# Multi-head queries: projected once in fp32, split once, and spread by fp16 0/1 matrices

## What was changed

Each stream's queries are projected once in fp32 (`q0`, `q1`, `q2`, 128 columns in `wp`). ScalarE takes the high fp16 half with its bias, VectorE the low one. TensorE then spreads both to the four stacked groups by eight fp16 products with 0/1 matrices. ScalarE copies the first two groups to `qs`, and VectorE the other two. The prologue casts the 0/1 matrices (128x1024) to fp16. The second expert product is fp32 in both kernels; the diff doesn't touch it.

```diff
-            def project_queries(m, s):
+            def spread_queries(m, s):
+                pe.wait_ge(k.q_lo[s], m + 1)
                 for g in range(G):
-                    cols = slice((G * m + g) * P, (G * m + g + 1) * P)
-                    last = mm(stacked_bank(s, g), k.wq[:, cols], part(k.xT, s), True, True)
+                    for c in range(2):
+                        last = mm(stacked_bank(s, g), k.spread_q[:, c, g, :], toks(k.qh[:, c], s), c == 0, c == 1)
                 last.then_inc(k.bank_filled[s], 1)
...
             for s in STREAMS:
                 pe.wait_ge(k.lo_done[s], split("k1"))
                 pe.wait_ge(k.base_done[s], 1)
-                project_queries(0, s)
+                project("q0", k.xT, bank_s(s)[:, 0:ST], s)
+            for s in STREAMS:
+                spread_queries(0, s)
             experts("queries0")
...
-            def mask_queries(m, s):
+            def queries_hi(m, s):
+                act.wait_ge(k.bank_filled[s], filled(f"p{m}"))
+                bank, dst = bank_s(s)[:, 0:ST], toks(k.qh[:, 0], s)
+                if m == 0:
+                    i = nc.scalar.copy(dst, bank)
+                else:
+                    i = nc.scalar.activation(dst, bank, ACT.Identity, bias=k.col(f"q{m}"))
+                i.then_inc(k.q_hi[s], 1)
+
+            def stack_queries(m, s):
                 act.wait_ge(k.bank_filled[s], filled(f"q{m}"))
-                for g in range(G):
-                    c = G * (m - 1) + g
-                    bias = 0.0 if m == 0 else k.qcol_lo[:, c:c + 1]
-                    nc.scalar.activation(k.q_lo[s][:, g, :], stacked_bank(s, g), ACT.Identity, scale=k.const("is_lo"),
-                                         bias=bias).then_inc(k.q_masked[s], 1)
+                nc.scalar.copy(toks(k.qs[:, 0:2], s), halves(bank_s(s))).then_inc(k.stack_q[s], 1)
...
+            def queries_lo(m, s):
+                dve.wait_ge(k.q_hi[s], m + 1)
+                bank, hi, dst = bank_s(s)[:, 0:ST], toks(k.qh[:, 0], s), toks(k.qh[:, 1], s)
+                if m == 0:
+                    i = V.tensor_tensor(dst, bank, hi, ALU.subtract)
+                else:
+                    i = V.scalar_tensor_tensor(dst, bank, k.col(f"q{m}"), hi, ALU.add, ALU.subtract)
+                i.then_inc(k.q_lo[s], 1)
+
             def stack_queries(m, s):
-                for g in range(G):
-                    if g % 2 == 0:
-                        dve.wait_ge(k.q_masked[s], G * m + g + 2)
-                    dst, bank, hi = toks(k.qs[:, g], s), stacked_bank(s, g), k.q_lo[s][:, g, :]
-                    if m == 0:
-                        i = V.tensor_tensor(dst, bank, hi, ALU.subtract)
-                    else:
-                        c = QCOL + G * (m - 1) + g
-                        i = V.scalar_tensor_tensor(dst, bank, k.cols[:, c:c + 1], hi, ALU.add, ALU.subtract)
-                    i.then_inc(k.stack_q[s], 1)
+                dve.wait_ge(k.bank_filled[s], filled(f"q{m}"))
+                V.tensor_copy(toks(k.qs[:, 2:4], s), halves(bank_t(s))).then_inc(k.stack_q[s], 1)
...
                 nc.scalar.copy(k.wg[:, 0, :], st_wg).then_inc(k.w_hi, 1)
+                nc.scalar.copy(k.spread_q[:].rearrange("p l g m -> p (l g m)"), st_spread)
...
+def _spread():
+    out = np.zeros((P, 2, G, P), np.float32)
+    for g in range(G):
+        for o in range(P):
+            feature = (4 * g + o // (4 * HD)) * HD + o // 4 % HD
+            out[feature, o % 4 // 2, g, o] = 1.0
+    return out.reshape(P, 2 * G * P)
```

More of the change, by code:

```diff
@@ L56 @@
 EPS = 1e-5
[L59 to L64, removed]
+WEIGHTS = ["q0", "k0", "q1", "k1", "v1", "o1", "rq", "rk", "rqs", "rks", "rv", "ro",
+           "q2", "k2", "v2", "o2", "fq", "fk", "fv", "fo"]
+COLS = ["k1", "v1", "k2", "v2", "fq", "fk", "q1", "q2"]
+B1COL = len(COLS)
 ROWS = {"o1": (0, 128), "o2": (128, 128), "fo": (256, 128), "fv": (384, 128), "bg": (512, 8), "abg": (520, 3)}
@@ L69 @@
 CONSTS = {"ident": (0, 128), "mean": (128, 128), "causal": (256, 64), "block": (320, 128),
-          "cos": (448, 64), "sin": (512, 64), "is_lo": (576, 1)}
-NCONST = 577
-FILLS = ["k0", "k1", "v1", "v2", "mc", "q0", "k2", "x1", "q1", "o1", "y1", "xq", "x3",
+          "cos": (448, 64), "sin": (512, 64)}
+NCONST = 576
+FILLS = ["k0", "k1", "v1", "v2", "mc", "p0", "q0", "k2", "x1", "p1", "q1", "o1", "y1", "xq", "x3",
          "rq", "rqs", "rk", "rks", "sv0", "ss0", "sp0", "so0", "sy0", "x4",
-         "q2", "o2", "y2", "x5", "sq1", "sk1", "sv1", "ss1", "sp1", "so1", "sy1", "x6"]
+         "p2", "q2", "o2", "y2", "x5", "sq1", "sk1", "sv1", "ss1", "sp1", "so1", "sy1", "x6"]
 PLACES = {"start": 2, "keys": 1, "values": 1, "mean": 0, "queries0": 3, "mha0": 6, "ln0": 1, "x1": 1,
@@ L158, in allocate @@
     k.wp = sb("wp", [P, len(WEIGHTS) * P])
-    k.wq = sb("wq", [P, ATTENTIONS * G * P])
+    k.spread_q = sb("spread_q", [P, 2, G, P], F16)
     k.wg = sb("wg", [P, 2, EXPERTS], F16)
@@ L167, in allocate @@
     k.cols = sb("cols", [P, B1COL + EXPERTS * EB])
-    k.qcol_lo = sb("qcol_lo", [P, 2 * G])
     k.rows = sb("rows", [P, NROW])
@@ L181, in allocate @@
     k.qs = sb("qs", [P, G, CT], F16)
+    k.qh = sb("qh", [P, 2, CT], F16)
     k.ks0 = sb("ks0", [P, G, 4, CT], F16)
@@ L287, in allocate @@
     k.spread_k = sems("spread_k")
-    k.q_masked = sems("q_masked")
+    k.q_hi = sems("q_hi")
+    k.q_lo = sems("q_lo")
     k.stack_q = sems("stack_q")
@@ L342, in allocate @@
     k.last_sem = k.m_ln_done = sem("m_ln_done")
-    assert k.last_sem.num - k.first_sem.num == 134
+    assert k.last_sem.num - k.first_sem.num == 136
     shared_buffers(nc, k)
@@ L362, in shared_buffers @@
     k.ra, k.rb = ([k.pr[:, s, 1, a:a + ST] for s in STREAMS] for a in (0, ST))
-    k.q_lo = [k.pt[:, s, 0].rearrange("p l (g t) -> p (l g) t", t=ST) for s in STREAMS]
     k.xdup = [k.sx[:, s, 0, :].rearrange("p (b d) -> p b d", d=D) for s in STREAMS]
@@ L396, in prologue @@
         st_wg = k.hh_f32[:, 0:EXPERTS]
+        st_spread = k.hh_f32[:, 512:512 + 2 * G * P]
         conv = [k.gB[:, 0, :], k.gB[:, 1, :], k.acc[:]]
@@ L421, in _ @@
                 act.dma_start(k.wp[:], ins["wp"]).then_inc(k.w_in, 16)
-                act.dma_start(k.wq[:], ins["wq"]).then_inc(k.w_in, 16)
+                act.dma_start(st_spread, ins["spread_q"]).then_inc(k.w_in, 16)
                 act.dma_start(st_wg, ins["wg"]).then_inc(k.w_in, 16)
@@ L483, in _ @@
                 step(V.tensor_scalar(k.scal[:, 1:2], k.row("abg")[:, 2:3], -1.0, None, ALU.mult))
-                step(V.tensor_scalar(k.qcol_lo[:], k.cols[:, QCOL:QCOL + 2 * G], k.const("is_lo"), None, ALU.mult))
                 dve.wait_ge(k.w_pe, 1)
@@ L587, in bank_g, with halves @@
         return k.pG[:, 512 * s:512 * s + 512]
+    def halves(bank):
+        return bank.rearrange("p (g t) -> p g t", g=2)
     def stacked_bank(s, g):
@@ L770, in multi_head @@
                         if i == 0:
-                            pe.wait_ge(k.stack_q[s], G * (m + 1))
+                            pe.wait_ge(k.stack_q[s], 2 * (m + 1))
                             pe.wait_ge(stack_k[s], 64)
@@ L846, in _ @@
                 pe.wait_ge(k.copy_done[s], copied("x1"))
-                project_queries(1, s)
+                project("q1", k.xT, bank_s(s)[:, 0:ST], s)
+            for s in STREAMS:
+                spread_queries(1, s)
             experts("queries1")
@@ L935, in _ @@
                 pe.wait_ge(k.copy_done[s], copied("x4"))
-                project_queries(2, s)
+                project("q2", k.xT, bank_s(s)[:, 0:ST], s)
+            for s in STREAMS:
+                spread_queries(2, s)
             experts("queries2")
@@ L1087, in _ @@
             for s in STREAMS:
-                mask_queries(0, s)
+                queries_hi(0, s)
+            for s in STREAMS:
+                stack_queries(0, s)
             experts("queries0")
@@ L1097, in _ @@
             for s in STREAMS:
-                mask_queries(1, s)
+                queries_hi(1, s)
+            for s in STREAMS:
+                stack_queries(1, s)
             experts("queries1")
@@ L1148, in _ @@
             for s in STREAMS:
-                mask_queries(2, s)
+                queries_hi(2, s)
+            for s in STREAMS:
+                stack_queries(2, s)
             experts("queries2")
@@ L1360, in _ @@
             for s in STREAMS:
+                queries_lo(0, s)
+            for s in STREAMS:
                 stack_queries(0, s)
@@ L1371, in _ @@
             experts("x1")
+            for s in STREAMS:
+                queries_lo(1, s)
             for s in STREAMS:
@@ L1494, in _ @@
             experts("x4")
+            for s in STREAMS:
+                queries_lo(2, s)
             for s in STREAMS:
@@ L1899, in _constants @@
     c[:, 512:576] = sin
-    c[:, 576] = q % 4 >= 2
     sel = np.zeros((S, EXPERTS, P), np.float32)
@@ L1914 @@
     rq, rk = t(a["L1_attn_wq"]), t(a["L1_attn_wk"])
```

(9 more changed lines are left out.)

## The program it belongs to

```python
x = ln(x + shaped_attention(x))      # m = 0: 16 heads, causal, no bias
x = ln(x + cross_attention(x, ctx))  # m = 1: q = x @ Wq.T + bq, 16 heads
x = ln(x + ternary_conv_ffn(x))
x = ln(x + rope_attention(x))        # one head
x = ln(x + cross_attention(x, ctx))  # m = 2: q = x @ w_q + b_q, 16 heads
x = ln(x + moe_ffn(x))               # one-head attention, then 8 experts, dense
```

## The kernel as it stood

| | |
|---|---|
| the profiled execution's own time | 835.37 us |
| its span, first to last instruction | 833.6 us |
| mean granted TensorE clock | 0.878 |
| busy: TensorE / VectorE / ScalarE / GpSimd | 625.5 / 517.6 / 385.4 / 132.5 us |
| fp32 stacked query products, into pS / pT (L676) | 33.9 / 31.0 us busy |
| VectorE stacking of queries with bias (L1201), one | 479 ns |
| ScalarE masking of queries with bias (L1017), one | 563 to 570 ns |
| fp16 products of 512 columns at full clock (L1601, L1602, L1603), starts | 594.97, 595.19, 595.41 us |

### One profiled run, no edit

The page is one execution under the profiler, slowest core; times in us unless marked ns, Lnnn a source line. Parts: engine busy times, 40 slices in busy tenths (PEclk is TensorE's granted clock), DMA queues, the critical chain, the costliest instruction groups (busy, mean ns, idle before and its releaser), DMA issues. The chain is left out here.

```text
span 833.6 us, 12636 instructions
## 1 busy us (share of the span) xinstructions
PE 625.5 (75%) x4506; PEld 373.1 (45%) x4506; DVE 517.6 (62%) x1410; ACT 385.4 (46%) x781; POOL 132.5 (16%) x145
## 2 busy tenths in 40 slices
PE   0556756666697899784898889784889889875995
PEld 0424424545454535453554435453545435452442
DVE  6757955594686755584686755674886755764012
ACT  1533613253564634452575544451756444542442
POOL 6323000101101111112001101112010101111112
PEclk9966766786898999898798999897998999996998
DMA  9531000001311000002301000002310000002000
GB/s 258 213 90 47 5 1 1 0 2 37 97 33 52 1 1 1 1 2 77 90 15 51 1 1 1 0 2 78 100 33 22 1 1 1 1 1 76 1 1 13
DMA packets 41986, 29.32 MB, mean 35 GB/s; under 512 B 3577, under 2 KB 40449, under 8 KB 41538
## 3 DMA queue, kind: packets, MB, share of 16 engines
q1 hardware_dynamic: 41042, 25.97, 10.6%
q10 hardware_dynamic: 880, 2.50, 0.9%
HBM read 21.11 MB, written 7.34 MB: 34 GB/s over the span
## 5 line engine op out<-in xcount | busy, mean ns | idle before, releaser
L1647 PE MATMUL pY<-hh,w2e 128*128 128x512 f32 x224 | 122.5, 629 | 3.4 <-DVE ym L1754 3.4
L1701 ACT ACTIVATE hh<-pZ,cols 128x512 f32<-128x512 f32 x107 | 73.7, 688 | 62.7 <-PE pZ L1603 62.2
L1529 POOL TENSOR_TENSOR rstd<-ve,half 128x2 f32<-128x2 f32 x40 | 29.1, 728 | 351.9 <-DVE ve L1292 351.3
L1805 POOL TENSOR_TENSOR acc<-acc,ym 128x512 f32<-128x512 f32 x32 | 40.5, 1265 | 249.7 <-DVE ym L1754 249.7
L1038 ACT ACTIVATE pr<-sx 128x512 f32<-128x512 f32 x96 | 58.0, 632 | 44.6 <-DVE sx L1223 44.5
L1215 DVE TENSOR_REDUCE mx<-pS 128x8 f32<-128x512 f32 x96 | 62.4, 683 | 12.2 <-PE pS L735 11.1
L746 PE MATMUL pT<-consts,pr 128*128 128x128 f32 x384 | 58.1, 294 | 9.9 <-DVE pt L1231 9.5
L1031 ACT CAST pt<-pT 128x512 f16<-128x512 f32 x96 | 53.0, 587 | 20.2 <-PE pT L746 20.1
L1231 DVE TENSOR_TENSOR pt<-pT,pt 128x512 f16<-128x512 f32 x96 | 61.6, 679 | 0.9 <-ACT pt L1031 0.9
L1223 DVE TENSOR_TENSOR sx<-pS,mx 128x512 f32<-128x512 f32 x96 | 61.3, 679 | 0.0
L713 PE MATMUL pG<-consts,x 128*128 128x128 f32 x80 | 21.0, 363 | 53.6 <-DVE x L1300 46.1
(11 more groups left out here) (207 smaller groups left out, 1268.1 us busy)
## 6 DMA issues: line engine op xcount, KB each, us to landing
k_scratch<-kh SPq DMA_DIRECT2D x48, 128.0 KB, 2.0
ks<-k_scratch SPq DMA_DIRECT2D x96, 64.0 KB, 2.0
sx<-in_x SPq DMA_DIRECT2D x20, 128.0 KB, 2.9
hh<-in_w1e SPq DMA_DIRECT2D x1, 2048.0 KB, 8.3
w2e<-in_w2e SPq DMA_DIRECT2D x1, 2048.0 KB, 13.4
xT<-in_xT SPq DMA_DIRECT2D x10, 128.0 KB, 2.4
cT<-in_cT SPq DMA_DIRECT2D x10, 128.0 KB, 2.5
x<-in_x SPq DMA_DIRECT2D x5, 256.0 KB, 3.1
```

What stands on the lines that cost most here:

```text
L1647: nc.tensor.matmul(down_to[e % len(down_to)], k.w2e[:, cols], k.hh[:, e % 2, j, :], start=(j == 0), stop=(j == EB - 1)).then_inc(k.down_b, 1)
L1701: nc.scalar.activation(k.hh[:, e % 2, j, :], banks[n % len(banks)], ACT.Relu, bias=col).then_inc(k.up_read, 1)
```

## Measured

Run time went up by 1.6%.

The changed kernel ("after" below) takes 847.89 us (843.18 to 849.66, four runs) against 834.56 us for the kernel before in the same job: a ratio of 1.016, 95% interval 1.0122 to 1.0198. It is slower by 13.3 us, 1.6%. The execution that was profiled is the fastest of them, 843.18 us, so the trace shows less of the loss (7.8 us of span) than the median has.

A forecast was written before the change was run, and what follows sets the result against it. The prediction took latency and the order of each engine's list to bind, not throughput. Its terms, -5 (six stages) - 5 (chunk 0) + 8.7 (first attention) + 3 (clock) + 0.5 (cast), gave +2.2 us: 836.8 us, range 828.5 to 845.

The forecast's parts named there:

- The second and third attention get shorter: Query stages of second and third attention: -5 us over six stages with experts (0.8 us each), -5 us in chunk 0.
- strongest way to the other side: Clock rises in the six stages (1.6 us each) and doesn't fall in the first attention: 829.3 us; no chance of its own.
- the prediction's term for chunk 0: Second and third attention, chunk 0: VectorE's stacking, 79.06 to 87.94, shortens by about 2.5 us; twice, -5 us.
- VectorE's list delivers the low half late, whatever the queries do: First attention, chunks 1 to 3: spreads wait, bias and units follow in series; scores +2.9 us, three times +8.7 us.
- Its idle stretch there is some 4 us: TensorE in the first attention, chunks 1 to 3: the clock may fall after the idle stretch; +3 us added.
- 0.5 us for the prologue's cast: Prologue: the extra cast adds 0.5 us.

## Looking back

### Why the prediction was wrong

The main cause of the outcome is the first attention of chunks 1 to 3. There the change makes TensorE wait 4.0 to 4.1 us for the low fp16 half of the queries, which VectorE takes only after its older work, puts the experts' bias and units behind that wait, and the granted clock falls from 1.0 to 0.5 in it or right at its end. These three stages cost 19.4 us. The kernel with this third of the change alone undone took 826.17 us against 833.38; with this third alone done, 853.91 us.

- **The second and third attention get shorter: right in direction, too small.** The prediction gave 10 us over eight stages: 5 us in chunk 0, and 0.8 us in each of the six other stages on the guess that the short gap for the halves would keep the clock low. The traces give 18.2 us: 6.9 us in chunk 0 and 11.3 us in the six, 1.9 us each. So one half of what the prediction called its strongest way to the other side came true, the clock that rises despite the short gap (it had 1.6 us a stage, and its 829.3 us add up to 829.2). In the third attention of chunk 1 the gap was 0.23 us and the clock stood at 1.0 from 341 us, 3 us after the first query product. In the prediction's term for chunk 0 the 79.06 to 87.94 us are not VectorE's stacking: 79.06 is the first query product on TensorE, and VectorE stacks from 83.77.
- **VectorE's list delivers the low half late, whatever the queries do, and the expert steps end up serially behind the spreads: right, in size too.** The prediction said 8.7 us in three chunks. With TensorE kept busy in the wait, so that the clock stayed at 1.0, the three stages were 2.83, 3.27 and 2.84 us longer than before, 8.9 us.
- **"Its idle stretch there is some 4 us, after which the clock may fall ...; I add 3 us for that": this is the step that failed.** The stretch was 4.0 to 4.1 us and the clock did fall, every time. The term measures 10.4 us in the traces (4.4, 4.4, 1.6). In chunk 2 the clock stood at 0.5 from 406 to past 418 us, over spreads (3.4 us where 1.7 would do), bias (2.07 us of matmul records against 1.12), both units and the scores. From the first spread to the scores' first product the changed kernel took 9.0 us (407.81 to 416.84), and the kernel with filler products, at the high level, 5.2 us (406.70 to 411.86): 3.9 us a chunk, where the prediction had set aside 1. The 8.8 us that 17 filler products gave back (847.89 to 839.14 us, in two jobs) agree with it in the medians.
- **No term for the single-head stage: the second step that failed.** The stretch from the fifth norm to the single-head scores grew from 4.2 to 6.9 us in chunks 1 and 2 and to 5.6 in chunk 3, 7.4 us in all with chunk 0, with the same instructions. The prediction put this at nothing. It is the clock: with 8 filler products ahead of that norm the stretch is 4.22 us again. Why the clock falls there in the one kernel and not in the other, after the same wait of 2.06 us, was not found: in chunks 1 to 3 the stretch was 4.2 us with only the first attention the new way and 5.9 us with the first two.
- **0.5 us for the prologue's cast.** The landmarks of chunk 0 show no such loss; the values' products start at 30.80 us against 31.54 in the kernel before.

The sum by the traces is -18.2 + 8.9 + 10.4 + 7.4 - 0.7 = +7.8 us, where the prediction had +2.2. Both steps that failed are prices of the clock: together 17.8 us, of which 3 had been set aside. That the second and third attention saved 8.2 us more than forecast hid a good half of the 14.8 us that were missing, which was luck. The median is +13.3 us, 5.5 us more than the traces have; 0.8 us of this is that the traced run of the kernel before, 835.37 us, was above its median. The traced execution of the changed kernel had the highest mean clock of its runs (0.863, against 0.846 to 0.856 in the four others on record), which by 2 x (1 - mean) x span is 231 us at the low level against 244 to 261. So the rest is likely more time at the low level, in stretches that no trace shows. The first attention of chunk 3 is one candidate: the changed kernel's trace shows 14.2 us there, and the two kernels with the third attention undone and with filler ahead of the fifth norm show 17.0 and 16.8 us. This was not measured.

The section "HAM oscillation — how this bites in real kernels" of the Trainium skill's page "TensorE: Matmul & The Clock Gate" states that waits between bursts of products bring the low clock back, so that the next burst begins slow. By that rule the 4 us wait costs what comes after it, and the trace agrees, with a granted clock of 0.97 from 404 to 406 us, in the wait of chunk 2, and 0.50 from 406 to 408. The section "What's actually happening" of that page states that the chip's watch over activity runs free of the program, so that one kernel shows different numbers of slow products from run to run. The runs agree in kind: the changed kernel took 843.18 to 849.66 us at mean clocks of 0.846 to 0.863, the shortest run at the highest, while the kernel before stayed within 831.85 to 836.1 us over the 26 runs of three jobs.

That most of the loss hangs on the order and not on the new way itself is shown by the kernel that has the changed kernel's instructions with bias and unit 0 ahead of the spreads: 830.11 us, against 847.89 us, and a ratio of 0.9964 to the kernel before. Not all of it does: the kernel with the first attention as before and the rest the new way took 826.17 us, a ratio of 0.991, so in the first attention the new way cost some 4 us even in the better order, at intervals that just touch (0.9933 to 0.9995, and 0.9884 to 0.9936).

### What to carry to other kernels

Here a short chain of small steps beat a long wide one where every engine in it was free to answer (the second and third attention), and lost where one was not (the first). Look, for each hop, at what stands ahead of it in that engine's list, and put independent work into the hop's wait instead of behind it. Where TensorE comes to wait some 4 us, count everything it runs afterwards at half the clock until a row shows otherwise; here that was more than the price of the order (10.4 against 8.9 us), and it varied from 1.6 to 4.4 us a chunk. A change can also move the clock's low stretches into stages that it doesn't touch (4.2 to 6.9 us here, with the same instructions), so compare those too.

### What the runs showed of the hardware

- The low level outlasts the wait by far. In the first attention of chunk 2 of the changed kernel TensorE waited 4.02 us and was then busy all of 408 to 414 us, and the clock stayed at 0.5 from 406 to past 418 us. In the third attention of its chunk 1 it was low from 338 to 341 us only.
- The same wait of 2.06 us ahead of the same transposes went with a clock of 1.0 in the kernel before and a fall within the next 2 us in the changed one, where the second pair of transposes took 0.69 us against 0.44.
- Products without any use can be worth their time: 17 of them, 3.83 us in a wait, took 8.8 us off the kernel. With 8 of them in another wait it took 3.7 us less, which is not clear of the spread of the runs.
- A VectorE copy of 128x512 from PSUM to fp16 took 0.69 us, one of ScalarE 0.58 us, two masked ScalarE activations of 128x256 1.02 us.
